# A first run-in of five tiles in its own order, layer norm's small operations on another engine, and tanh in a PSUM bank

### What does this kernel compute?

```python
h = relu(layernorm(x))
# block 1
h = relu(adj @ (h @ Wg0 + bg0)); h = relu(adj @ (h @ Wg1 + bg1))
for p in 1..4:                       # an LSTM over windows of p nodes
    last = lstm_last(Wih[p-1], Whh[p-1], bias, windows(h, p))
    h[:, every p-th node] = last
x = x + h
# block 2
h = relu(layernorm(x))
y = relu(batchnorm(A_hat @ h @ W1.T + b1)); x = x + batchnorm(y @ W2.T + b2)
# LSTM cell: c = sigmoid(f)*c + sigmoid(i)*tanh(g);  h = sigmoid(o)*tanh(c)
```

### What was edited?

The first five tiles (before: three are normalised directly, and the pipeline fills by itself) are written out by hand on every engine in an order of their own, with `f_in` joined by a second buffer, finer loads and finer semaphores. The small operations of layer norm between its statistics and its power go from VectorE to GpSimd, for all 32 tiles of both norms. In the LSTMs with windows 2 to 4 tanh of the cell is written into the PSUM bank of the forget gate instead of the SBUF place of the cell gate; the waits follow. The diff, cut to its core (`first_layer`, `second_features` and the like are the old stages as functions):

```diff
-DIRECT = 3
+DIRECT = 5
...
+        def ln_buffer(t):
+            return t % 2 if early(t) else 0
+        def features(t):
+            odd = gates[:, 0, I_, :].rearrange("p (b d) -> p b d", b=TB)
+            return odd if early(t) and t % 2 else f_in
...
+            load_rows(0)
+            load_rows(1)
+            sp.dma_start(graph_sb[:], graph).then_inc(graph_loaded, 16)
+            load_rows(2)
+            sp.dma_start(gcn_b_sb[:], gcn_b.partition_broadcast(P)).then_inc(gcn_b_loaded, 16)
+            load_rows(3)
+            sp.dma_start(w_raw[:, 0:1, :], lstm_w[:, 0:1, :]).then_inc(w_loaded[0], 16)
+            sp.dma_start(lstm_b_sb[:], lstm_b).then_inc(lstm_b_loaded, 16)
+            sp.wait_ge(x_dma[3], 16)
+            load_rows(4)
+            sp.dma_start(w_raw[:, 6:7, :], lstm_w[:, 6:7, :]).then_inc(w_loaded[1], 16)
+            load_rows(5)
+            sp.dma_start(w_raw[:, 1:6, :], lstm_w[:, 1:6, :]).then_inc(w_loaded[2], 16)
+            load_rows(6)
+            load_rows(7)
...
+            def variance(n):
+                pool.wait_ge(ln_halves, n + 1)
+                nc.gpsimd.tensor_tensor(half[:, 1, :], st[:, :, 1], st[:, :, 4], ALU.subtract).then_inc(ln_steps, 1)
+                nc.gpsimd.tensor_tensor(half[:, 2, :], st[:, :, 2], st[:, :, 5], ALU.add)
+                nc.gpsimd.tensor_tensor(half[:, 0, :], st[:, :, 1], st[:, :, 4], ALU.add).then_inc(ln_sums, 1)
+                pool.wait_ge(ln_steps, 3 * n + 1)
+                nc.gpsimd.tensor_tensor(half[:, 3, :], half[:, 1, :], mhalf[:], ALU.mult).then_inc(ln_steps, 1)
+                pool.wait_ge(ln_sums, n + 1)
+                nc.gpsimd.tensor_tensor(neg_mean[:], half[:, 0, :], mhalf[:], ALU.mult)
+                nc.gpsimd.tensor_scalar(half[:, 4, :], half[:, 2, :], 1.0 / P, EPS, ALU.mult, ALU.add)
+                pool.wait_ge(ln_steps, 3 * n + 2)
+                nc.gpsimd.tensor_tensor(half[:, 3, :], half[:, 3, :], half[:, 3, :], ALU.mult).then_inc(ln_steps, 1)
+                pool.wait_ge(ln_steps, 3 * n + 3)
+                nc.gpsimd.tensor_tensor(var_eps[:], half[:, 3, :], half[:, 4, :], ALU.add).then_inc(ln_stats, 1)
+            def last_normalised(n):
+                if early(n):
+                    at_least(pool, f_ready, n - 1)
+                elif isinstance(n, int) and n == DIRECT:
+                    pool.wait_ge(f_ready, n)
                 else:
                     pool.wait_ge(xn_ready, n - DIRECT)
+            def rstd_and_shift(n):
+                u = ln_buffer(n)
+                pool.wait_ge(ln_stats, n + 1)
+                nc.gpsimd.tensor_tensor(rstd[:, u, :], var_eps[:], mhalf[:], ALU.pow).then_inc(rstd_done, 1)
+                pool.wait_ge(rstd_done, n + 1)
+                nc.gpsimd.tensor_tensor(shift[:, u, :], neg_mean[:], rstd[:, u, :], ALU.mult).then_inc(ln_ready, 1)
+            def layernorm_rstd(n):
+                variance(n)
+                last_normalised(n)
                 rstd_and_shift(n)
...
             layernorm_rstd(0)
             layernorm_rstd(1)
+            layernorm_rstd(2)
+            weights_lo(0)
+            layernorm_rstd(3)
+            layernorm_rstd(4)
+            first_cell(0)
+            weights_lo(1)
+            layernorm_rstd(5)
+            layernorm_rstd(6)
...
             def rstd_and_turn(n, u, first, last, job):
+                if first <= 1 <= last:
+                    variance(NT + n - 1)
+                    pool.wait_ge(f_ready, NT + n - 1)
+                    rstd_and_shift(NT + n - 1)
                 if first == 0 and n % 2 == 0:
                     turn(NT // 2 + n // 2)
-                if first <= 1 <= last:
-                    pool.wait_ge(ln_stats, NT + n)
-                    pool.wait_ge(f_ready, NT + n - 1)
-                    rstd_and_shift(NT + n - 1)
...
             def normalise(rows, n):
+                u = ln_buffer(n)
                 act.wait_ge(ln_ready, n + 1)
-                at_least(act, agg_done, n)
+                at_least(act, agg_done, n - 1 if early(n) else n)
                 for b in range(TB):
-                    a = nc.scalar.activation(f_in[:, b:b + 1, :], rows[:, :, b * P:(b + 1) * P], ACT.Relu,
-                                             bias=shift[:, b:b + 1], scale=rstd[:, b:b + 1])
+                    a = nc.scalar.activation(features(n)[:, b:b + 1, :], rows[:, :, b * P:(b + 1) * P], ACT.Relu,
+                                             bias=shift[:, u, b:b + 1], scale=rstd[:, u, b:b + 1])
+                    if isinstance(n, int) and n == 0 and b < TB - 1:
+                        a.then_inc(f_entry_ready, 1)
                 a.then_inc(f_ready, 1)
...
-                nc.scalar.activation(gates[:, q, G_:G_ + 1, 0:n], c[:, ds(g, 1), 0:n], ACT.Tanh).then_inc(tanh_ready, 1)
+                nc.scalar.activation(forget_bank(job), c[:, ds(g, 1), 0:n], ACT.Tanh).then_inc(tanh_ready, 1)
...
-                        at_least(act, {I_: c_ready, G_: hid_ready, O_: hid_lo_ready if prev or job.k < LAST else hid_ready}[gt], buffers_used)
+                        at_least(act, {I_: c_ready, G_: c_ready, O_: hid_lo_ready if prev or job.k < LAST else hid_ready}[gt], buffers_used)
...
+            for t in range(3):
+                normalise(X[:, t:t + 1, :], t)
+            copy_aggregate(1)
+            weights_hi(0)
+            sequence_hi(0)
+            copy_aggregate(2)
+            normalise(X[:, 3:4, :], 3)
+            act.wait_ge(bias_ready, 1)
+            first_gates(0)
+            weights_hi(1)
+            sequence_hi(1)
+            copy_aggregate(3)
+            normalise(X[:, 4:5, :], 4)
...
-            LN = 4
-            def halves(t):
-                for b in range(TB):
+            def halves(t, n, entries=range(TB)):
+                if isinstance(n, int):
+                    at_least(dve, ln_sums, n)
+                for b in entries:
                     a = nc.vector.bn_stats(st[:, b, :], X[:, ds(t, 1), b * P:(b + 1) * P])
-                a.then_inc(ln_steps, 1)
-            def variance(n):
-                dve.wait_ge(ln_steps, LN * n + 1)
-                nc.vector.tensor_tensor(half[:, 0, :], st[:, :, 1], st[:, :, 4], ALU.add)
-                nc.vector.tensor_tensor(half[:, 1, :], st[:, :, 1], st[:, :, 4], ALU.subtract)
-                nc.vector.tensor_tensor(half[:, 2, :], st[:, :, 2], st[:, :, 5], ALU.add).then_inc(ln_steps, 1)
-                dve.wait_ge(ln_steps, LN * n + 2)
-                nc.vector.scalar_tensor_tensor(half[:, 3, :], half[:, 1, :], 0.25, half[:, 1, :], ALU.mult, ALU.mult)
-                nc.vector.tensor_scalar(half[:, 4, :], half[:, 2, :], 1.0 / P, EPS, ALU.mult, ALU.add
-                                        ).then_inc(ln_steps, 1)
-            def hand_over(n):
-                dve.wait_ge(ln_steps, LN * n + 3)
-                at_least(dve, ln_ready, n)
-                nc.vector.tensor_scalar(neg_mean[:], half[:, 0, :], -0.5, None, ALU.mult).then_inc(ln_steps, 1)
-                nc.vector.tensor_tensor(var_eps[:], half[:, 3, :], half[:, 4, :], ALU.add).then_inc(ln_stats, 1)
+                if TB - 1 in entries:
+                    a.then_inc(ln_halves, 1)
...
+            for t in range(3):
+                dve.wait_ge(x_dma[chunk_of(t)], 16)
+                halves(t, t)
+            dve.wait_ge(agg_done, 1)
+            nc.vector.tensor_copy(agg[:], ps[:, 0, :]).then_inc(agg_ready, 1)
+            dve.wait_ge(row_bias_done, 1)
+            nc.vector.tensor_copy(row_bias[:], ps[:, 7, 0:P])
+            nc.vector.tensor_scalar(neg_row_bias, ps[:, 7, 0:P], -1.0, None, ALU.mult).then_inc(row_bias_ready, 1)
+            dve.wait_ge(x_dma[chunk_of(3)], 16)
+            halves(3, 3, range(2))
+            dve.wait_ge(row_bias_ready, 1)
+            first_layer(0)
+            halves(3, 3, range(2, TB))
+            dve.wait_ge(u2_bias_done, 1)
+            nc.vector.tensor_tensor(u2_bias, ps[:, 7, P:2 * P], u2_bias, ALU.add).then_inc(u2_bias_ready, 1)
+            dve.wait_ge(u2_bias_ready, 1)
+            second_features(0)
+            first_layer(1)
+            dve.wait_ge(lstm_b_loaded, 16)
+            nc.vector.tensor_tensor(lstm_bias[:], lstm_b_sb[:, 0, :], lstm_b_sb[:, 1, :], ALU.add
+                                    ).then_inc(bias_ready, 1)
+            sequence_lo(0)
+            dve.wait_ge(x_dma[chunk_of(4)], 16)
+            halves(4, 4)
+            second_features(1)
+            dve.wait_ge(x_dma[chunk_of(5)], 16)
+            halves(5, 5)
+            first_layer(2)
+            sequence_lo(1)
+            second_features(2)
+            first_layer(3)
+            normalise(5)
+            dve.wait_ge(x_dma[chunk_of(6)], 16)
+            halves(6, 6)
+            dve.wait_ge(x_dma[chunk_of(7)], 16)
+            convolutions(DIRECT, 0, 5)
+            with dve.Fori(DIRECT + 1, NT - 3) as i:
...
-                nc.vector.tensor_tensor(gates[:, q, O_, 0:n], gates[:, q, O_, 0:n], gates[:, q, G_, 0:n],
```

(167 more changed lines are left out.)

65 lines of the change are left out of this document (10 added, 55 removed).

### Where does the old version spend its time?

One profiled execution on the slowest core, in us unless ns is written; L12 is line 12 of the kernel. 1 busy time (PEld: TensorE's weight loads), 2 busy tenths in 40 slices (PEclk: granted clock), 3 DMA queues, 4 the chain that ended last, 5 costly groups with the idle time before them and its releaser, 6 DMA issues.

```text
span 435.6 us, 8705 instructions
## 1 busy us (share of the span) xinstructions
PE 408.7 (94%) x2399; PEld 335.9 (77%) x2399; DVE 320.5 (74%) x858; ACT 316.9 (73%) x626; POOL 225.8 (52%) x242
## 2 busy tenths in 40 slices
PE   6899999998999999999999999999599999889984
PEld 6678888876778888999999989999577765443363
DVE  3888999788476667767556667777767889867766
ACT  3557777777887767777678787776568888869544
POOL 2446666678666554655555557888545456210000
PEclk9899999999999999999999999999989999999999
DMA  7800000000000000000000000000000000000027
GB/s 255 339 25 1 0 0 0 1 1 2 0 2 0 0 2 0 2 0 0 2 1 0 2 1 2 0 2 0 2 0 2 2 2 0 0 2 0 0 80 305
DMA packets 3626, 11.21 MB, mean 26 GB/s; under 512 B 784, under 2 KB 1168, under 8 KB 3216
## 3 DMA queue, kind: packets, MB, share of 16 engines
q1 hardware_dynamic: 3600, 10.90, 6.6%
HBM read 6.71 MB, written 4.19 MB: 25 GB/s over the span
## 4 chain that ended last, share of the span: by engine, by line
PE 54%; DVE 15%; issue 13%; POOL 8%; ACT 7%; POOLq 0%; ACTq 0%; DVEq 0%
PE ps L989 13%; PE ps L991 13%; PE ps L990 13%; PE ps L983 10%; ACT f_in L554 2%; POOL gates L496 2%; PE ps L1010 2%; DVE gates L840 2%; PE ps L1065 2%; ACT gates L577 2%; POOL turned L518 2%; DVE c L864 1%; DVE st L682 1%; ACT gates L559 1%; DVE ps L861 1%
## 5 line engine op out<-in xcount | busy, mean ns | idle before, releaser
L559 ACT ACTIVATE gates<-ps,lstm_bias 128x512 f32<-128x512 f32 (+2 forms) x264 | 138.8, 568 | 35.4 <-PE ps L991 31.3
L989 PE MATMUL ps<-h_hi,w_hi 128*128 (+3 forms) x264 | 86.0, 326 | 2.0 <-ACT gates L559 1.9
L840 DVE TENSOR_TENSOR gates<-gates 128x336 f32<-128x336 f32 (+2 forms) x64 | 48.6, 760 | 52.1 <-ACT gates L577 52.1
L990 PE MATMUL ps<-h_lo,w_hi 128*128 (+3 forms) x264 | 83.7, 317 | 0.0
L991 PE MATMUL ps<-h_hi,w_lo 128*128 (+3 forms) x264 | 83.6, 317 | 0.0
L989 PE MATMUL ps<-rec_hi,w_hi 128*128 (+3 forms) x240 | 80.1, 334 | 3.2 <-DVE rec_lo L781 3.2
L991 PE MATMUL ps<-rec_hi,w_lo 128*128 (+3 forms) x240 | 79.0, 329 | 0.0
L990 PE MATMUL ps<-rec_lo,w_hi 128*128 (+3 forms) x240 | 78.7, 328 | 0.0
L491 POOL TENSOR_TENSOR rec_lo<-gates,rec_hi 128x256 fp32r<-128x256 f32 (+5 forms) x48 | 44.6, 929 | 35.7 <-DVE rec_hi L844 35.7
L437 POOL TENSOR_TENSOR rstd<-var_eps,mhalf 128x4 f32<-128x4 f32 x32 | 32.5, 1015 | 47.1 <-ACT f_in L554 28.3
L989 PEld LDWEIGHTS ps<-h_hi,w_hi 128*128 128x128 f32 x264 | 50.0, 189 | 7.5 <-issue 2.3
(11 more groups left out here) (102 smaller groups left out, 771.3 us busy)
## 6 DMA issues: line engine op xcount, KB each, us to landing
out<-X SPq DMA_DIRECT2D x6, 512.0 KB, 2.8
X<-x SPq DMA_DIRECT2D x2, 1024.0 KB, 13.9
c<-lstm_w SPq DMA_DIRECT2D x1, 1792.0 KB, 10.1
X<-x SPq DMA_DIRECT2D x3, 512.0 KB, 8.8
out<-X SPq DMA_DIRECT2D x4, 256.0 KB, 2.1
X<-x SPq DMA_DIRECT2D x2, 256.0 KB, 3.1
graph_sb<-graph SPq DMA_DIRECT2D x1, 256.0 KB, 4.1
lin_sb<-lin_w SPq DMA_DIRECT2D x2, 128.0 KB, 2.1
```

The costliest lines, as they stand in the source:

```text
L559: nc.scalar.activation(dst, ps[:, k_bank, 0:n], func, bias=bias).then_inc(done, 1)
L840: nc.vector.tensor_tensor(gates[:, q, O_, 0:n], gates[:, q, O_, 0:n], gates[:, q, G_, 0:n], ALU.mult).then_inc(hid_ready, 1)
L989: nc.tensor.matmul(out_at, weight(0, m)[:, w], hi, start=start, stop=False)
L990: nc.tensor.matmul(out_at, weight(0, m)[:, w], lo, start=False, stop=False)
```

### How long did it take before?

| what | value |
|---|---|
| time, median of 3 runs | 436.81 us (435.18 to 437.37) |
| profiled execution: time / span | 437.34 / 435.6 us |
| TensorE busy | 408.7 us (94%) |
| VectorE busy | 320.5 us (74%) |
| ScalarE busy | 316.9 us (73%) |
| GpSimd busy | 225.8 us (52%) |

### What happened to the run time?

Slower: a run takes 0.92% more time than it did.

The changed kernel takes 440.63 us (median; 439.31 to 442.07) against 436.8 us of the kernel before in the same series: a ratio of 1.0092, 95% interval 1.007 to 1.0115. It is slower, and it lies outside the predicted range.

What follows compares the result with a forecast made beforehand. The prediction took TensorE to bound the kernel almost everywhere, so an earlier start counts in full. Gains of 3 us at the start, 1 us in the closing stage and 0.3 us in the recurrence gave 432.5 us, range 429 to 436.

Steps and rivals of the forecast that it cites:

- 1 us of gain: Closing stage: seven small operations leave VectorE (busy 35.60 of 40 us), but ScalarE (35.25) stays; counted as 1 us.
- strongest way to the other side: Convolutions: GpSimd's 5.1 us of a 5.6 us tile becomes 6.2 with waits; 6 us lost, about 439 us; slower: 0.09.
- 3 us of gain: Run-in: first gate product near 18 us instead of 24.51, less about 2 us older products and 1.5 us ScalarE normalising.
- 0.3 us for tanh in the bank: Recurrence: VectorE's product of output gate and tanh (870 ns) gets shorter, but TensorE has no gap there; 0.3 us.

### Why was the prediction wrong?

Forecast were 432.5 us; measured were 440.63, slower than before. Two parts of the change cost 4.1 and 3.5 us, against some 4 us that the rest brings.

**The main cause** is a step that the prediction never priced. For the closing stage it counted 1 us of gain, because seven small operations leave VectorE there ("Seven small operations leave VectorE, but ScalarE stays"). The same hunk of the diff also swaps two steps in GpSimd's program: the rearranging of two tiles for TensorE's transposes moves behind the layer norm of the tile ahead. In order, GpSimd then does the norm and waits for ScalarE first, and near 367 us TensorE stands 3.9 us for the rearranged tiles (0.3 us in the kernel before); its granted clock goes to 0.50 and stays there to about 376 us, so the loss is paid a second time in slow matmuls (2.88 us for four that took 1.83). With this order put back alone the kernel took 436.51 us, 4.1 us less than the changed kernel; with the order left changed and the small operations back on VectorE it took 441.14 us. So the order does it alone. Who does the second norm's small operations is worth nothing measurable: 436.51 us on GpSimd, 436.59 on VectorE. The 1 us of the forecast was wrong as well, because VectorE's 35.60 busy us of 40 did not set the pace.

**The second cause** is the one that the prediction named as its strongest way to the other side, GpSimd running full in the convolutions (slower: chance 0.09). It had counted 5.1 us of GpSimd for a tile of 5.6 in the steady loop and left the waits between the operations out of the sum; for the run-in, where it counted on 3 us of gain ("That leaves 3 us"), it did not count GpSimd at all. There GpSimd's queue also holds the splitting of weights and several tiles' norms close together. The first gate product came at 18.39 us, as forecast (18), 6.12 us ahead of the kernel before; but the lead was 0.69 us at the third tile and -0.74 at the fourth. With the rearranging step first again and the small operations of the second norm back on VectorE the kernel took 436.59 us, with those of both norms back 433.13 us: the first norm's operations on GpSimd cost 3.5 us. Part of that is lost in the run-in (2.35 us at the fourth tile) and part in the steady loop and its end, which the forecast's sum priced at nothing (4.65 us at the sixteenth tile, of which some 1.6 are won back later). In that loop GpSimd was busy 18.70 of 20 us in the changed kernel at 5.61 us a tile, and 18.84 with the rearranging step put back, where a tile took 5.73. With both norms' operations back on VectorE, the sixteenth tile's gate product starts 2.2 us ahead of the kernel before, so the hand-written order and the finer loads do bring most of the 3 us that were forecast, and the placement of the small operations took them away.

**Recurrence.** The prediction counted 0.3 us for tanh in the bank, since TensorE has no gap there. That change alone, in the kernel before, gave 435.28 against 437.11 us (ratio 0.994, 0.9911 to 0.9968), and 2.2 us in its trace. VectorE's product of output gate and tanh fell from 870 to 689 ns at 512 elements. The gain is not in the dense stretches, where TensorE moved only 0.2 to 0.3 us ahead: 0.9 us come between 224 and 258 us, where the last stages of the recurrence follow one another and TensorE waited up to 0.8 us for ScalarE, and 1 us more between 303 and 337 us, where the recurrence passes into the closing stage. The reason was right, and the size was wrong because the stretch that was looked at (180 to 220 us) holds no such place.

**The sum in one line**, by medians: 433.13 us with run-in order and tanh; 436.59 with the first norm's operations on GpSimd; 436.51 with the second's as well; 440.63 with the turning step behind the norm. That the first of these lies close to the forecast of 432.5 us is luck in part: the run-in brought 2.2 us and not 3, tanh some 2 and not 0.3, VectorE's relief in the closing stage nothing and not 1.

### What carries over to other kernels?

Read a diff for the order in each engine's queue as carefully as for its operations: two swapped lines on an engine that was busy for 18.92 of 40 us there cost 4.1 us, as much as the run-in's order and tanh in the bank bring together (437.11 to 433.13 us), because a step that another engine waits for came to stand behind a wait. Before work is moved to an idle engine, count its whole chain with the waits in it, in the steady loop and in the tightest stretch (here the run-in), and not its busy time alone. And price a stall of TensorE with the clock that follows it, not with its length alone.

### What did the runs show of the hardware?

VectorE's product of two SBUF operands stretches when GpSimd works at the same time, and does not when one operand lies in PSUM. The timeline of the kernel before at 155 us:

```profile
155.11 1.28 POOL L496 TENSOR_TENSOR gates<-gates 128x512 f32<-128x512 f32 x1
...
155.25 1.50 DVE L840 TENSOR_TENSOR gates<-gates 128x336 f32<-128x336 f32 x1 [1.25 <-ACT gates L577]
```

and of the changed kernel in the same step:

```profile
155.62 1.29 POOL L550 TENSOR_TENSOR gates<-gates 128x512 f32<-128x512 f32 x1
...
155.99 0.50 DVE L906 TENSOR_TENSOR gates<-gates,ps 128x336 f32<-128x336 f32 x1 [1.62 <-ACT ps L630]
```

1.50 us became 0.50. The bank is not faster by itself: of the sixteen 128x512 products in the kernel before, with both operands in SBUF, the eight that ran while GpSimd had nothing under way took 0.69 us each, the same as from the bank (689 ns); seven of the eight that overlapped one took 0.77 to 1.60 us. The Trainium skill, "GPSIMD Engine Reference", section "1. Specifications", says that GpSimd shares its SBUF interfaces with VectorE and that instructions with two SBUF inputs contend; the trace agrees with 1.50 against 0.50 us.

A wait of 2.3 to 2.4 us of TensorE in the run-in was followed by a lower clock in two traces (0.68 and 0.50 in the windows from 34 to 38 us of the changed kernel) and by none in three others with the same run-in (1.00 in all windows from 32 to 40 us with the turning step put back). In the former the steady loop ran at 5.61 us a tile, in the latter at 5.73, so that the sixteenth gate product stands at 107.6 or about 109 us although the code up to there is the same. Why the loop settles at either pace was not tried and stays open. In the changed kernel and the one with the turning step put back the difference is gone by 336 us (335.74 and 335.85 us for the same product); between kernels with the second norm's operations on VectorE 1.4 us of it are left there (334.78 with the turning step behind the norm, 336.19 with it first), so single traces bear out the sizes above to no better than that.
